# Cross-attention in a fused decoder layer: stacking both channel halves with one transfer, and clipping three PSUM banks with one instruction

## What was changed

1. The order of the channels on the partitions is changed (on the host, in the weights), so that the two halves of one partition are two neighbouring heads. One transfer then stacks both halves: 6 for the keys and 6 for the queries of a batch, all issued by SyncE, each of twice the bytes, in runs twice as long (1,444 bytes for keys where 722 stood, 400 for queries where 200 stood). Key transfers now wait for both halves.
2. SyncE issues the high parts of queries and keys first, then the mid and low parts of the queries, then those of the keys; GpSimd splits the queries ahead of the keys' second half.
3. The three banks of bank_st become one tensor of three banks, and one clip instruction covers all three (121 partitions of 1,200 elements) where three stood (400 elements each); it waits for all three groups of scores, and all shifts wait for it.

```diff
--- before.py
+++ after.py
@@ -906,7 +906,7 @@
         row_f = sb("row_f", [1, TILES])
 
         bank_s = ctx.enter_context(nc.psum_tensor("bank_s", [128, 2, 512], F32))
-        bank_st = [ctx.enter_context(nc.psum_tensor(f"bank_st{i}", [128, 512], F32)) for i in range(3)]
+        bank_st = ctx.enter_context(nc.psum_tensor("bank_st", [128, 3, 512], F32))
         bank_v = ctx.enter_context(nc.psum_tensor("bank_v", [128, 512], F32))
         bank_o = ctx.enter_context(nc.psum_tensor("bank_o", [128, 512], F32))
         bank_m = ctx.enter_context(nc.psum_tensor("bank_m", [128, 512], F32))
@@ -938,7 +938,7 @@
         CONSTS = 12
         SENT = 4 * 16
         scattered = (scattered0, scattered1)
-        STACKED = 6 * CC * 16
+        STACKED = 6 * 16
         block = ctx.enter_context(nc.Block())
 
         @block.sync
@@ -957,34 +957,28 @@
 
             def stack(b, r):
 
-                def spread(dst, part, slots, parts, c, done):
-                    n = part.shape[3]
+                def spread(dst, part, slots, parts, done):
+
+                    n = CC * part.shape[3]
                     for slot in slots:
                         row = 16 * slot
-                        heads8 = dst[row:row + 16, r, 8 * c * n:8 * (c + 1) * n].rearrange("p (h n) -> p h n", h=8)
-                        sp.dma_start(heads8, part[:, parts, c]).then_inc(done, 16)
+                        heads = dst[row:row + 16, r, 0:8 * n].rearrange("p (h n) -> p h n", h=8)
+                        sp.dma_start(heads, part[:, parts].rearrange("p c n -> p (c n)")).then_inc(done, 16)
 
                 until(st_summed, 12 * (b - 2))
                 until(s_summed, 8 * (b - 2))
-                until(k_high, CC * b + 1)
-                spread(k_st, k_part, (0, 2, 5), 0, 0, k_stacked)
-                until(k_mid, CC * b + 1)
-                spread(k_st, k_part, (1, 4), 1, 0, k_stacked)
-                until(k_low, CC * b + 1)
-                spread(k_st, k_part, (3,), 2, 0, k_stacked)
                 until(q_high, b + 1)
-                for c in range(CC):
-                    spread(q_st, q_part, (0, 1, 3), 0, c, q_stacked)
+                spread(q_st, q_part, (0, 1, 3), 0, q_stacked)
+                until(k_high, CC * (b + 1))
+                spread(k_st, k_part, (0, 2, 5), 0, k_stacked)
                 until(q_mid, b + 1)
-                for c in range(CC):
-                    spread(q_st, q_part, (2, 4), 1, c, q_stacked)
+                spread(q_st, q_part, (2, 4), 1, q_stacked)
                 until(q_low, b + 1)
-                for c in range(CC):
-                    spread(q_st, q_part, (5,), 2, c, q_stacked)
+                spread(q_st, q_part, (5,), 2, q_stacked)
                 until(k_mid, CC * (b + 1))
-                spread(k_st, k_part, (1, 4), 1, 1, k_stacked)
+                spread(k_st, k_part, (1, 4), 1, k_stacked)
                 until(k_low, CC * (b + 1))
-                spread(k_st, k_part, (3,), 2, 1, k_stacked)
+                spread(k_st, k_part, (3,), 2, k_stacked)
 
             for tile, src in WEIGHTS:
                 sp.dma_start(tile[:], src).then_inc(w_loaded, 16)
@@ -1150,8 +1144,8 @@
                 routes = p == 1 and not (isinstance(b, int) and b < 3)
                 sends = p == 0 and not (isinstance(b, int) and b < 4)
                 if more_than(b, 1):
+                    split_q(b + 1)
                     split_k(b + 1, 1)
-                    split_q(b + 1)
                 diag(b, 1)
                 if more_than(b, 2):
                     norm(b + 2)
@@ -1212,15 +1206,6 @@
                 after(act, k_stacked, STACKED * b)
                 act.activation(k_part[:, 0, c], kf[:, c], ACT.Copy).then_inc(k_high, 1)
 
-            def stack_second(b, r):
-
-                after(act, st_summed, 12 * (b - 2))
-                after(act, s_summed, 8 * (b - 2))
-                act.wait_ge(k_high, CC * (b + 1))
-                for slot in (0, 2, 5):
-                    half = k_st[16 * slot:16 * slot + 16, r, 8 * S:16 * S].rearrange("p (h n) -> p h n", h=8)
-                    act.dma_start(half, k_part[:, 0, 1]).then_inc(k_stacked, 16)
-
             def turned(b):
                 act.wait_ge(xn_turned, b + 1)
                 act.activation(xn_t[:], bank_v[:, 0:CC * T].rearrange("p (c t) -> p c t", c=CC),
@@ -1240,7 +1225,7 @@
                 for c in range(3):
                     act.wait_ge(shifted, 3 * n + c + 1)
                     after(act, pv_summed, n - 1)
-                    act.activation(prob[0:KEYS[c], t % 2, c], bank_st[c][0:KEYS[c], 0:4 * T],
+                    act.activation(prob[0:KEYS[c], t % 2, c], bank_st[0:KEYS[c], c, 0:4 * T],
                                    ACT.Exp).then_inc(exp_done, 1)
 
             def out_copy(b):
@@ -1304,7 +1289,6 @@
                 keys_high(b, 1)
                 queries(b)
                 if b == 0:
-                    stack_second(0, 0)
                     for c in range(3):
                         values(0, 0, c)
 
@@ -1332,8 +1316,6 @@
                         norm3(b - 1, (q - 1) % 4, i if q else i - 1)
                     if t == 0 and routed:
                         second_row(b - 2, (q - 2) % 4)
-                    if t == 0 and more_than(b, 1):
-                        stack_second(b + 1, (b + 1) % 3)
                     if more_than(b, 2) and t >= 2:
                         keys(b + 2, t - 2)
                     if more_than(b, 2) and t == 2:
@@ -1377,9 +1359,9 @@
                 dve.tensor_scalar(neg_max[:, 4 * t:4 * t + 4], neg_raw[:, 4 * t:4 * t + 4], CLAMP, -CLAMP,
                                   ALU.min, ALU.max).then_inc(neg_done, 1)
 
-            def clip(n, c):
-                dve.wait_ge(st_summed, 3 * n + c + 1)
-                tile = bank_st[c][0:KEYS[c], 0:4 * T]
+            def clip(n):
+                dve.wait_ge(st_summed, 3 * n + 3)
+                tile = bank_st[0:KEYS[0], :, 0:4 * T]
                 dve.tensor_scalar(tile, tile, CLAMP, -CLAMP, ALU.min, ALU.max).then_inc(clipped, 1)
 
             def normalise(b):
@@ -1487,8 +1469,7 @@
                         maxima(n + 1, (t + 1) % 4, 0)
                     if t == 0 and p == 0 and b >= 4:
                         place(2 * i - 2 + q // 2, q // 2)
-                    for c in range(3):
-                        clip(n, c)
+                    clip(n)
                     if t == 1 and b:
                         normalise(b - 1)
                     if go:
@@ -1573,7 +1554,7 @@
                     h = 4 * t + j
 
                     at = h * S + KEY0[c]
-                    mm = pe.matmul(bank_st[c][0:WIDE, j * T:(j + 1) * T], k_st[:, r, at:at + WIDE],
+                    mm = pe.matmul(bank_st[0:WIDE, c, j * T:(j + 1) * T], k_st[:, r, at:at + WIDE],
                                    q_st[:, r, h * T:(h + 1) * T], start=(j == 0),
                                    stop=False, skip_group_check=True)
                 mm.then_inc(st_summed, 1)
@@ -1581,8 +1562,8 @@
             def shift(n, t, c):
                 if c == 0:
                     pe.wait_ge(diag_done, n + 1)
-                pe.wait_ge(clipped, 3 * n + c + 1)
-                pe.matmul(bank_st[c][0:WIDE, 0:4 * T], ones_b[:],
+                    pe.wait_ge(clipped, n + 1)
+                pe.matmul(bank_st[0:WIDE, c, 0:4 * T], ones_b[:],
                           neg_diag[:, t % 2].rearrange("p j t -> p (j t)"), start=False, stop=True,
                           skip_group_check=True).then_inc(shifted, 1)
 
@@ -1985,7 +1966,7 @@
 
     def by_channel(v):
 
-        return v.reshape(*v.shape[:-1], CC, NH // CC, 16).swapaxes(-1, -2).reshape(v.shape)
+        return np.moveaxis(v.reshape(*v.shape[:-1], NH // CC, CC, 16), -3, -1).reshape(v.shape)
 
     def halves(v):
```

## The program it belongs to

```python
q = (query @ Wq + bq).reshape(B, Nq, H, D).transpose(0, 2, 1, 3)
k = (key_value @ Wk + bk).reshape(B, Nkv, H, D).transpose(0, 2, 1, 3)
v = (key_value @ Wv + bv).reshape(B, Nkv, H, D).transpose(0, 2, 1, 3)
attn = jnp.einsum('bhqd,bhkd->bhqk', q, k) * scale
attn = jnp.clip(attn, -CLAMP, CLAMP)
attn = jax.nn.softmax(attn, axis=-1)
...
x = jnp.einsum('bhqk,bhkd->bqhd', attn, v).reshape(B, Nq, Cq)
return x @ Wo + bo
```

## The kernel as it stood

| | us |
|---|---|
| median of 3 runs | 1598.24 |
| the profiled execution, its own time | 1601.04 |
| its span in the profile | 1599.2 |
| TensorE busy | 1355.0 (85%) |
| VectorE busy | 990.7 (62%) |
| ScalarE busy | 580.0 (36%) |
| GpSimd busy | 800.5 (50%) |
| granted TensorE clock, mean | 0.938 of full speed |

### One profiled run, no edit

The page is one execution under the profiler, slowest core; times in us unless marked ns, Lnnn a source line. Parts: engine busy times, 40 slices in busy tenths (PEclk is TensorE's granted clock), DMA queues, the critical chain, the costliest instruction groups (busy, mean ns, idle before and its releaser), DMA issues. The chain is left out here.

```text
span 1599.2 us, 31778 instructions
## 1 busy us (share of the span) xinstructions
PE 1355.0 (85%) x9914; PEld 910.6 (57%) x9915; DVE 990.7 (62%) x2297; ACT 580.0 (36%) x1420; POOL 800.5 (50%) x1138
## 2 busy tenths in 40 slices
PE   3788788878855999999988888999985799999996
PEld 2456455545643566666666666666653466666664
DVE  2587987887760578787878877688874122222221
ACT  1333233323311355455555545555542122121221
POOL 3234632552344557677777777777764122222222
PEclk9899999999965899899999999899986899999999
DMA  4992000000003545555555565555541222222221
GB/s 145 304 325 65 1 1 1 0 0 1 1 1 68 87 95 113 109 116 108 119 111 116 117 118 110 90 116 120 116 111 40 40 45 45 43 46 46 46 43 23
DMA packets 180331, 128.03 MB, mean 80 GB/s; under 512 B 69010, under 2 KB 173090, under 8 KB 180194
## 3 DMA queue, kind: packets, MB, share of 16 engines
q1 hardware_dynamic: 154066, 103.35, 27.6%
q0 software_dynamic: 12304, 14.10, 5.7%
q10 hardware_dynamic: 13824, 8.88, 3.4%
HBM read 36.10 MB, written 44.83 MB: 51 GB/s over the span
## 5 line engine op out<-in xcount | busy, mean ns | idle before, releaser
L1372 DVE TENSOR_REDUCE neg_raw<-bank_s 100x2 f32<-100x722 f32 x256 | 230.1, 899 | 72.7 <-PE bank_s L1566 61.3
L1243 ACT ACTIVATE prob<-bank_st 120x400 f32<-120x400 f32 (+1 forms) x384 | 166.4, 513 | 191.8 <-PE bank_st L1585 191.8
L1907 POOL DMA_INDIRECT out<-result,target x57 | 88.2, 1548 | 266.9 <-DVE result L1881 263.7
L1383 DVE TENSOR_SCALAR bank_st<-bank_st 120x400 f32<-120x400 f32 (+1 forms) x384 | 196.3, 572 | 0.0
L751 PE MATMUL bank_l<-q_heads,k 128*100 128x192 f32 (+4 forms) x512 | 126.9, 390 | 61.9 <-DVE attn L565 49.8
L1566 PE MATMUL bank_s<-k_st,q_st 96*128 96x361 bf16 x512 | 127.9, 332 | 47.3 <-DMA k_st<-k_part 37.4
L1892 DVE TENSOR_TENSOR hidden<-silu,ebank_v 128x512 f32<-128x512 f32 x57 | 39.2, 688 | 196.9 <-PE ebank_v L1816 196.9
L751 PEld LDWEIGHTS bank_l<-q_heads,k 128*100 128x100 f32 x512 | 82.8, 180 | 112.8 <-DVE attn L565 43.5
L399 ACT ACTIVATE q_heads<-q 32x192 f32<-32x192 f32 (+3 forms) x168 | 62.1, 370 | 226.2 <-DVE q L524 215.0
L1089 POOL TENSOR_TENSOR neg_diag<-xident_b,neg_max 100x400 bf16<-100x400 bf16 x128 | 109.3, 854 | 52.6 <-DVE neg_max L1377 50.1
L1816 PE MATMUL ebank_g<-expert_w,rows_t 128*128 x228 | 110.0, 605 | 1.1 <-DVE rows_t L1872 0.8
(11 more groups left out here) (207 smaller groups left out, 2729.7 us busy)
## 6 DMA issues: line engine op xcount, KB each, us to landing
slot_rows<-empty SPq DMA_DIRECT2D x9, 2967.0 KB, 26.1
k_st<-k_part SPq DMA_DIRECT2D x288, 90.2 KB
q_st<-q_part SPq DMA_DIRECT2D x384, 25.0 KB
kv<-in_ctx_t SPq DMA_DIRECT2D x32, 270.8 KB
k_st<-k_part ACTq DMA_DIRECT2D x96, 90.2 KB
expert_w<-in_w SPq DMA_DIRECT2D x16, 512.0 KB, 3.8
rows<-slot_rows SPq DMA_DIRECT2D x57, 129.0 KB
residual<-in_w SPq DMA_DIRECT2D x16, 256.0 KB, 4.2
```

Of the source, the lines that this page charges most:

```text
L1243: act.activation(prob[0:KEYS[c], t % 2, c], bank_st[c][0:KEYS[c], 0:4 * T], ACT.Exp).then_inc(exp_done, 1)
L1372: dve.tensor_reduce(neg_raw[:, h:h + 2], bank_s[0:T, :, 0:S], AX.X, ALU.max, negate=True).then_inc(max_done, 1)
L1383: dve.tensor_scalar(tile, tile, CLAMP, -CLAMP, ALU.min, ALU.max).then_inc(clipped, 1)
```

## Expected

It took the matmul engine to set the pace in the attention stage, its largest idle reason being the wait for stacking transfers. Of that 36.6 us it counted 30 as gained, clip and ScalarE's issues nothing: 1598 - 30 = 1568 us, range 1556 to 1587.

## Measured

Change in run time: +4.0%.

The change makes the kernel slower: 1662.15 us (median of 8 runs, 1655.69 to 1665.5) against 1596.96 us, a ratio of 1.0399 with a 95% interval of 1.0378 to 1.0419. The profiled execution after has a span of 1667.3 us, 68.1 us more than before; its mean granted TensorE clock is 0.913 where it was 0.938.

A forecast was written before the change was run, and what follows sets the result against it.

The forecast's parts named there:

- TensorE's idle time in this stage ends with the stacking transfers: Attention stage, 560 to 1210 us: first score matmul waits 36.6 us for stacking transfers in 24 batches; 30 us counted as gained.
- Twelve issues where fifteen stood end 2.2 us sooner: SyncE's queue behind the query's first part: 15 issues took 11.3 us, 12 take about 9.0, so the last comes earlier.
- The transfers land 3 us after the last issue, as before: Start of a batch's scores: TensorE starts them about 3 us after SyncE's last key issue; the lag was carried over unchanged.
- may take back a little: Stacking transfers: twice as long and all sent in one burst, they may return a little of the gain; no separate size.
- The worst case: Six key transfers crowd behind both halves, the last landing 1.5 us later: 1645 us over 31 batches; chance of slower 0.04.
- the 1.8 us counted as gain: Per batch in SyncE's queue: last issue 2.2 us earlier, less some 0.4 us for the key's first part awaiting its second half.
- The clip is neutral: VectorE's clip before the shift matmuls: one of about 1.5 us for three taking 1.54 us, no gain, no loss.

## Looking back

### Why the prediction was wrong

It forecast 1568 us, 30 us faster; the kernel became 65 us slower. Point by point:

- **TensorE's idle time in this stage ends with the stacking transfers.** Right. With half of the key bytes left out, and likewise with the first half of the keys sent early, the wait disappears and the time falls to 1558.5 and 1553.5 us. The size was right as well, even low: 30 us forecast, about 41 obtained where the wait really went.
- **Twelve issues where fifteen stood end 2.2 us sooner.** Right in kind, and low. In the batches that were read they took 8.3 us where fifteen had taken 11.3 and 9.0 was forecast, so they ended 3.0 us sooner.
- **The transfers land 3 us after the last issue, as before.** This is the step that failed. The lag was taken as a property of a transfer. It was that of a lightly loaded DMA: in the kernel before, SyncE issued the 541 KB of the keys' first half in the 6 us ahead of the query transfers, 841 KB followed the last projection, and the DMA engines were only 0.33 busy in the 4 us in which the last three issues were made. One transfer for both halves can't start before the second half exists, so all 1,383 KB follow, and the 16 DMA engines are full until the scores can start, at 121 GB/s in the batch that was read. The lag became 7.25 us, 7.3 on average over the batches that waited, where it had been 3.04 and 2.9. What the forecast called "may take back a little" was 4.2 us in the batches that were read, against 3.0 us gained in the queue. The difference, 1.2 us per batch, agrees with the 35.8 us of more waiting in all.
- **The worst case.** The crowd of key transfers had been named as the strongest way to a slower kernel, at up to 1645 us, and given a chance of 0.04. Its price could have been had from sizes: 541 KB moved behind the last projection, at the 110 GB/s that the stage sustained, is 4.9 us per batch, more than twice the 1.8 us counted as gain. Its price of 1.5 us more waiting per batch was not low (35.8 us over 31 batches are 1.15); the kernel came out above 1645 us because the price left the clock out.
- **The clock.** It was not in the sum and is about half of the loss (38.8 us of matmul time). After most of these waits TensorE ran at half clock (1.2 GHz), after 24 of the 27 between 560 and 1210 us, where in the kernel before it did so after 8 of 24: in the batch that was read the granted clock was 1.00 until a gap of 1.48 us in TensorE's work and 0.50 in the stretch from 931 to 933 us. In the whole kernel the same matmuls took 1393.8 us for 1355.0, beside 35.8 us more waiting; with the waits gone, in the run with the first half sent early, they took 1338.5 us. The Trainium skill, in "TensorE: Matmul & The Clock Gate", section "HAM oscillation — how this bites in real kernels", describes the same pattern: a matmul loop that waits for a DMA in each round starts every round with the clock throttled. The trace agrees in kind, but the waits in the page's example are of 3 to 5 us, and here 2.4 us on average, and 1.48 us in the batch that was read, were followed by half clock.
- **The clip is neutral.** Right. Alone in the kernel before it gave a ratio of 1.0005 (0.9986 to 1.0025). It takes 1.41 us where three took 1.54, and neither is what the shifts wait for, save 2.9 us in all.

The main cause, outright: joining the halves moved 541 KB per batch from a stretch in which the DMA engines were 0.33 to 0.53 busy into the burst that the next scores wait for. The pair that shows it has half transfers of the same 722-byte runs and the new order of channels in both: with the first half sent early the kernel took 1553.5 us, with all sent after the last projection 1740.8 us. Of these 187 us a part belongs to six more issues behind the projection (three on SyncE, three on ScalarE). But the kernel before has as many issues there (15 on SyncE, 3 on ScalarE) and runs as short, and its scores started 2.9 us after the last of SyncE's issues on average, where those of the kernel with all sent late started 6.7 us after it. That bytes and not issues are the core of it is shown by the changed kernel with half of the key bytes left out, at the same count of issues: 1558.5 us against 1662 (on two chips, where the kernel before took 1594.1 and 1597.0 us).

Open: what sets the rate of the burst. The engines are shown as full at 121 GB/s, while in stretches that hold a load of the next context as well they moved 200 and more. Every stacking transfer writes 16 partitions only. With the order of the slots changed, so that successive transfers write other partitions, the time came to 1.0293 of that before instead of 1.0399 (on different chips), but the lag hardly moved (7.0 us on average for 7.3), so this does not show what sets the rate. The Trainium skill, in "SBUF — State Buffer", section "Door 1: The DMA port swizzle", has the partitions 0 to 15 reach 4 of 16 ports, with 104 GB/s measured; by this rule a burst to one such group at a time would run at a quarter of the full rate, and 121 GB/s is near it. But early in the same burst, with only stacking transfers issued, the engines moved 173 GB/s at a share of 0.64, from 917 to 918 us, so the rule alone does not give the rate. No run here measured a transfer to 16 partitions by itself.

### What to carry to other kernels

Before merging transfers, ask when the last byte of the merged one is ready, and what the early ones were hiding: the cost of issuing and the cost of moving are separate, and fewer issues help only while the engines behind them are not full. Count the bytes between the last producer and the first consumer, divide by the rate that the profile shows for such transfers, and compare with the time that is there. And price a wait on TensorE at its length plus the slow clock that may follow; here both were the same size.

### What the runs showed of the hardware

- Waits of 2.4 us per batch, where they had been 1.5, cost as much again in clock: 35.8 us of more waiting and 38.8 us of more matmul time, at a mean granted clock of 0.913 for 0.938. In the run with the first half early the mean granted clock was 0.951, with all halves late 0.900.
- The busy share of the DMA engines is no measure of what they move: 0.66 of the stage at 102 GB/s after, 0.47 at 112 GB/s with the first half early, for the same bytes per batch. A packet's recorded time grows with the crowd: one of 722 bytes took 50 ns on average with the first half sent early and 107 ns with all sent late.
- One VectorE clip of 1,200 columns in three banks took 1.41 us and three of 400 took 1.54 in a row: the fixed part of a following instruction of this kind is, by an estimate from these two, about 0.06 us here, not the 0.15 that a line through single durations of 0.57 us for 400 and 1.41 us for 1,200 columns gives.
